# Summing a mixture of experts into its rows group by group, with combine weights spread for each group on chip, in place of one product over outputs gathered through DRAM

## The chip, the cores and the metric

The kernel runs on one core of one Trainium2 chip. The metric is the time of the core in microseconds (us), the median of three runs. All data is float32.

## What is computed

One layer of a language model on 16 sequences of 128 tokens, 192 wide: embedding with layer norm, causal linear attention, and a soft mixture of 64 experts. The change is in the last of these:

```python
logits = jnp.einsum('bmd,dnp->bmnp', xn, phin)
d = jax.nn.softmax(logits, axis=1)
b_, m_, n_, p_ = logits.shape
c = jax.nn.softmax(logits.reshape(b_, m_, n_ * p_), axis=-1).reshape(b_, m_, n_, p_)
xs = jnp.einsum('bmd,bmnp->bnpd', xn, d)
h = jax.nn.gelu(jnp.einsum('bnpd,ndh->bnph', xs, w1) + b1[None, :, None, :], approximate=False)
ys = jnp.einsum('bnph,nhd->bnpd', h, w2) + b2[None, :, None, :]
y = jnp.einsum('bnpd,bmnp->bmd', ys, c)
```

with 16 sequences (b), 128 tokens (m), 64 experts (n), p = 1, 192 features (d) and 768 hidden (h). The last line is the combine, with weights c that sum to one over the experts; d sums to one over the tokens. The weights w1 and w2 are 37.7 MB each and are read once.

## The kernel before, in words

Up to about 160 us the kernel computes embedding, attention and the slots xs; the change doesn't touch that part. Then a loop runs over 8 groups (g = 0 to 7) of 8 experts. The 128 partitions of a group's tiles hold 8 experts x 16 sequences. For each group:

- TensorE multiplies the slots by w1 (the "w1 stage", 24 products, two instructions each), ScalarE and VectorE each copy half of the result out of PSUM (`h_copied`), TensorE transposes it in 6 pieces (`h_turned`), VectorE adds b1 (`bias_added`), ScalarE applies Gelu (`act_ready`), and TensorE multiplies by w2 into PSUM bank 4 (the "w2 stage", 24 products; `w2_used`). ScalarE copies the even experts' rows (`y_low`) and VectorE the odd ones' (`y_ready`) into `y_sb[g % 2]`.
- SyncE (SP) loads the weights. There are 8 ring slots, each for a pair of experts, 4 for a group. For g from 2 on SP waits until w1 of group g - 2 is used (`w1_used`), issues four w1 loads, then waits for `w2_used` of group g - 2 and issues four w2 loads; each also waits for an earlier load, so that three or four are in flight. In the last group each w2 load is split into two halves. SP's issues are in program order, so SP always loads all of a stage before the next.
- ScalarE's DMA queue stores `y_sb` to DRAM (`slot_outputs`, groups 0 to 5). Before its work of group 6 it reads all 48 experts' outputs back at once into `slot_out`, experts on the partitions, beside whose rows b2 was copied (`b2_spread`).
- The combine weights are softmaxed by VectorE in group 1 (`SOFT` = 1), transposed by TensorE in `turn_combine` (16 transposes, since each expert appears twice, for its output and for b2), and copied to `combine_t`. The weights of the last 16 experts go through DRAM to partitions of (expert, sequence), and VectorE spreads them: `spread_weights[u]` has, in each (expert, sequence) row, the weights in that sequence's 128 columns and zeros elsewhere, so that a product with `y_sb` sums over a group's experts for one sequence.
- In `combine_early`, at the start of group 7, TensorE sums for each of the 16 sequences the 48 experts and b2 (L647) and group 6 (L648), two sequences to a bank, banks 5 to 7 in turn; VectorE adds each bank to `hidden` (L981). After group 7 come 16 products with the spread weights of group 7 (L692), 8 adds and 8 output transfers.

Most matmuls run through a helper that is line 414 (before) and 403 (changed), all transposes through line 260 (before) and 249 (changed).

Of the kernel before, what the change touches and what calls it, by code (L numbers as in the profile page):

```python
# [5 lines left out]
F32 = mybir.dt.float32  # L6
# [6 lines left out]
P = 128  # L13
B, S = 16, 128
D = 192
# [7 lines left out]
EARLY_NE = NE - 2 * G  # L23
# [19 lines left out]
def tower_kernel(nc, x, types, tok_table, pos_table, type_table, gamma, beta, wq, wk, wv, wo, phi, scale,  # L43
                 w1, b1, w2, b2, out):
    with ExitStack() as ctx:
# [15 lines left out]
        def carve(tensor, at, sizes):  # L61
# [7 lines left out]
        (slot_out, h_sb, h_t, act_t, y_sb0, y_sb1, last_weights, batch_of_row, b2_rows), end = carve(  # L69
            late, 0, [B * D, F, F, F, D, D, 2 * S, B, D])  # L70
        moe_end = end
        logit = slot_out[:, 0:B * NE].rearrange("p (b n) -> p b n", b=B)
        logit_twice = slot_out[:, B * NE:3 * B * NE].rearrange("p (b e n) -> p b e n", b=B, e=2)
        slot_out = slot_out.rearrange("p (b d) -> p b d", b=B)
# [4 lines left out]
        b2_rows = b2_rows[NE:P, :]  # L79
        last_weights = last_weights.rearrange("p (u m) -> p u m", u=2)  # L80
# [5 lines left out]
        def w2_slot(k):  # L86
            return ring[:, k * SLOT + W1C:(k + 1) * SLOT].rearrange("p (e t d) -> p e t d", e=2, t=KT2)

        spread_weights = [w1_slot(u).rearrange("p k f -> p (k f)")[:, 0:B * S].rearrange("p (b m) -> p b m", b=B)
                          for u in range(2)]  # L90
        assert B * S <= W1C
# [67 lines left out]
        b2_spread = sem("b2_spread")  # L159
# [72 lines left out]
        comb_ready = sem("comb_ready")  # L232
        comb_turned = sem("comb_turned")
        combine_ready = sem("combine_ready")
        y_stored = [sem(f"y_stored{i}") for i in range(2)]
        y_loaded = sem("y_loaded")
        rows_zeroed = sem("rows_zeroed")
        weights_stored = sem("weights_stored")
        weights_loaded = sem("weights_loaded")
        weights_spread = sem("weights_spread")  # L240
        early_combined = sem("early_combined")
        early_added = sem("early_added")
# [3 lines left out]

        y_dram = nc.dram_tensor("slot_outputs", [EARLY_NE * B, D], F32, kind="Internal").ap()
        weights_dram = nc.dram_tensor("last_combine_weights", [2 * G, B, S], F32, kind="Internal").ap()
# [16 lines left out]
        def _(sp):  # L265
# [67 lines left out]
            for c in range(NC):  # L333
                sp.wait_ge(added, c + 1)
                sp.dma_start(out[J * c:J * (c + 1)].rearrange("b m d -> m b d"),
                             hidden[:, J * c:J * (c + 1), :]).then_inc(out_stored, 16)
# [75 lines left out]
        def _(pe):  # L412
# [212 lines left out]
            def turn_combine():  # L625
                pe.wait_ge(comb_ready, 2)
                for n in range(4):
                    if n == 3:
                        pe.wait_ge(combine_ready, 1)
                    for b in range(4):  # L630
                        twice = logit_twice[:, 4 * n + b].rearrange("p e n -> p (e n)")
                        ins = turn(pe, psum[:, 5 + n % 3, b * S:(b + 1) * S], twice, P)
                    ins.then_inc(comb_turned, 1)

            def combine_early():
                pe.wait_ge(b2_spread, 1)
                pe.wait_ge(y_loaded, 16)
                pe.wait_ge(weights_spread, 2)
                pe.wait_ge(combine_ready, 4)
                pe.wait_ge(y_ready, NG - 1)  # L640
                for c in range(NC):
                    if c >= 3:
                        pe.wait_ge(early_added, c - 2)
                    for j in range(J):
                        b = c * J + j
                        to = psum[:, 5 + c % 3, j * D:(j + 1) * D]
                        pe.matmul(to, combine_t[:, b, :], slot_out[:, b, :], start=True, stop=False)  # L647
                        ins = pe.matmul(to, spread_weights[0][:, b, :], y_sb[0], start=False, stop=True)  # L648
                    ins.then_inc(early_combined, 1)

            for g in range(NG):
                i, u = g // 2, g % 2
                if g == NG - 1:
                    combine_early()
# [20 lines left out]
                if g > 0:  # L675
                    pe.wait_ge(y_ready, g)
                for t in range(KT2):
# [5 lines left out]
                    for k in range(GP):  # L683
                        ins = mm(psum[32 * k:32 * k + 32, 4, 0:2 * D], act_t[:, t, 32 * k:32 * k + 32],
                                 w2_slot(GP * u + k)[:, :, t, :], t == 0, t == KT2 - 1)
                ins.then_inc(w2_used, 1)

            pe.wait_ge(y_ready, NG)
            pe.wait_ge(early_added, NC)
            for c in range(NC):  # L690
                for j in range(J):
                    ins = pe.matmul(psum[:, c, j * D:(j + 1) * D], spread_weights[1][:, c * J + j, :], y_sb[1],  # L692
                                    start=True, stop=True)
                ins.then_inc(combined, 1)

        @block.vector
        def _(dve):
# [272 lines left out]
            def spread_last_weights():  # L970
                dve.wait_ge(weights_loaded, 16)
                step(dve.tensor_reduce(batch_of_row, ident.rearrange("p (e b) -> p b e", b=B), AX.X, ALU.add))
                for u in range(2):
                    dve.tensor_tensor(spread_weights[u], last_weights[:, u:u + 1, :].to_broadcast([P, B, S]),
                                      batch_of_row.unsqueeze(2).to_broadcast([P, B, S]), ALU.mult)\
                        .then_inc(weights_spread, 1)

            def add(c, bank, ready, done_adding):
                dve.wait_ge(ready, c + 1)
                rows = hidden[:, c * J:(c + 1) * J, :]  # L980
                dve.tensor_tensor(rows, rows, psum[:, bank, 0:J * D].rearrange("p (j d) -> p j d", j=J), ALU.add)\  # L981
                    .then_inc(done_adding, 1)

            turned_logits = psum[:, 5:7, :].rearrange("p k (b n) -> p (k b) n", n=NE)

            for g in range(NG):
                i, u = g // 2, g % 2
                if g == NG - 1:
                    for c in range(NC):
                        add(c, 5 + c % 3, early_combined, early_added)  # L990
# [19 lines left out]
                if g == NG - 2:  # L1010
                    spread_last_weights()
                dve.wait_ge(y_low, g + 1)
                dve.copy_predicated(y_sb[u], odd.to_broadcast([P, D]), psum[:, 4, D:2 * D]).then_inc(y_ready, 1)  # L1013
                if g == SOFT:
# [3 lines left out]
                    for e in range(2):  # L1018
                        dve.tensor_tensor(logit_twice[:, :, e, :], logit, rec_c.unsqueeze(2).to_broadcast([P, B, NE]),
                                          ALU.mult).then_inc(comb_ready, 1)  # L1020
                if g == SOFT + 2:

                    dve.wait_ge(comb_turned, 4)
                    dve.wait_ge(b2_loaded, 16)
                    dve.tensor_copy(slot_out[NE:P], b2_rows.unsqueeze(1).to_broadcast([NE, B, D]))\
                        .then_inc(b2_spread, 1)
                    dve.memset(slot_out[NE // 2:NE], 0.0).then_inc(rows_zeroed, 1)

# [193 lines left out]
```

## Time and profile before

| | |
|---|---|
| median of 3 runs | 330.44 us (329.15 to 331.61) |
| the profiled execution | 329.8 us, span of the trace 328.1 us |
| mean granted TensorE clock | 0.88 |
| TensorE busy | 237.1 us (72%) |
| VectorE / ScalarE / GpSimd busy | 154.1 / 102.2 / 66.9 us |
| read from and written to HBM | 80.61 MB and 2.49 MB |
| chain that ended last | DMA 37%, TensorE 33%, VectorE 11%, ScalarE 8% |

Times in the trace's rows are from the start of the span. A granted clock of 1.00 is the full 2.4 GHz, 0.50 is 1.2 GHz. Busy shares are means over parts of the program that have different limits, so the rows below are of single stretches. SPq and ACTq are the instruction queues of SyncE and ScalarE, whose DMA issues they show; a DMA runs on after its issue.

### The profile page before, as it was taken

The numbers are of one execution on the slowest core, as the hardware profiler recorded it, in microseconds if no ns is written. First come the engines' busy times: TensorE is split into PE (matmuls) and PEld (weight loads), VectorE is DVE, ScalarE is ACT, GpSimd is POOL, SyncE is SP. The second block draws the span as 40 slices with busy tenths as digits, with TensorE's granted clock in tenths as the row PEclk, the third lists the DMA queues.
The fourth block names the chain that finished last, engine by engine and source line by source line (L and its number), as shares of the span: only waits on it lengthen the run. The fifth ranks groups of instructions, "written<-read, shape, count | busy, mean of one in ns | idle before, by whom it ended". The sixth has DMA issues, their size and how long they took to land.

```text
span 328.1 us, 5436 instructions
## 1 busy us (share of the span) xinstructions
PE 237.1 (72%) x2197; PEld 150.8 (46%) x2197; DVE 154.1 (47%) x446; ACT 102.2 (31%) x227; POOL 66.9 (20%) x70
## 2 busy tenths in 40 slices
PE   2947688898989989875669875674465556179876
PEld 2936365576757667553324441221122222029525
DVE  6799657686786956653031650205200201703315
ACT  0200545658676585842231460200200201100110
POOL 4720876878516101011000000000000000000000
PEclk9985789999999999997589999856976987769979
DMA  6962185556870000059249999999999999999706
GB/s 77 266 249 84 20 296 157 206 141 210 291 298 1 2 2 2 1 215 421 91 153 410 418 424 416 416 426 402 420 425 411 419 418 382 314 421 390 286 0 192
DMA packets 23081, 83.45 MB, mean 254 GB/s; under 512 B 2736, under 2 KB 9360, under 8 KB 18896
## 3 DMA queue, kind: packets, MB, share of 16 engines
q1 hardware_dynamic: 17360, 77.78, 60.6%
q0 software_dynamic: 1920, 2.36, 3.5%
q10 hardware_dynamic: 3776, 2.97, 3.4%
q8 instruction: 17, 0.28, 0.3%
q14 instruction: 8, 0.07, 0.1%
HBM read 80.61 MB, written 2.49 MB: 253 GB/s over the span
## 4 chain that ended last, share of the span: by engine, by line
DMA 37%; PE 33%; DVE 11%; ACT 8%; issue 6%; POOL 2%; SPq 1%; POOLq 0%; DVEq 0%; ACTq 0%
DMA ring<-in_L_ffn_w_dram 35%; PE psum L414 25%; PE psum L260 3%; ACT ring L1080 3%; ACT ring L1066 2%; DVE late L733 2%; POOL late L391 2%; PE psum L692 2%; PE psum L647 2%; PE psum L648 2%; DMA late<-in_L_tok_tok_table_dram,late 1%; DVE ring L728 1%; ACT late L1089 1%; ACT ring L1068 1%; DVE late L802 1%
## 5 line engine op out<-in xcount | busy, mean ns | idle before, releaser
L414 PE MATMUL psum<-ring 128*32 128x128 f32 (+5 forms) x912 | 67.4, 334 | 12.2 <-ACT ring L1080 5.4
L414 PE MATMUL psum<-ring,late 128*32 128x384 f32 (+2 forms) x432 | 53.3, 572 | 23.2 <-DMA ring<-in_L_ffn_w_dram 18.9
L414 PEld LDWEIGHTS psum<-ring 128*32 128x32 f32 (+3 forms) x912 | 46.2, 154 | 29.8 <-issue 19.8
L414 PE MATMUL psum<-ring,slots_t 128*32 128x384 f32 x384 | 43.4, 614 | 20.5 <-DMA ring<-in_L_ffn_w_dram 19.1
L414 PEld LDWEIGHTS psum<-ring,late 128*32 128x32 f32 (+1 forms) x432 | 24.1, 141 | 47.6 <-issue 47.6
L414 PEld LDWEIGHTS psum<-ring,slots_t 128*32 128x32 f32 x384 | 16.1, 135 | 46.5 <-issue 44.8
L728 DVE SCALAR_TENSOR_TENSOR ring<-ring,late 128x512 f32<-128x512 f32 x48 | 31.4, 694 | 11.4 <-ACT ring L1080 10.2
L992 DVE COPY late<-psum 128x384 f32<-128x384 f32 x8 | 7.6, 946 | 52.9 <-PE psum L414 52.9
L414 PE MATMUL psum<-late 128*128 128x128 f32 (+1 forms) x144 | 30.1, 348 | 2.4 <-ACT late L1109 1.3
L260 PE MATMUL psum<-ident,late 128*128 128x128 f32 x120 | 20.1, 287 | 16.0 <-ACT late L1169 4.3
L1080 ACT ACTIVATE ring<-psum 128x512 f32<-128x512 f32 x48 | 26.1, 595 | 14.0 <-PE psum L414 14.0
L1169 ACT COPY late<-psum 128x384 f32<-128x384 f32 x8 | 7.6, 950 | 71.4 <-PE psum L414 71.4
L1013 DVE COPY_PREDICATED late<-odd,psum 128x192 f32<-128x192 int32 x8 | 3.0, 372 | 57.1 <-ACT late L1188 57.1
L414 PEld LDWEIGHTS psum<-late 128*128 128x128 f32 x144 | 23.4, 222 | 6.2 <-issue 2.0
L260 PEld LDWEIGHTS psum<-ident,late 128*128 128x128 f32 x120 | 13.5, 142 | 24.8 <-ACT late L1169 7.5
L391 POOL TENSOR_TENSOR late<-late 128x4 f32<-128x4 f32 (+2 forms) x9 | 13.2, 1465 | 54.4 <-DVEq L956 54.3
L260 PE MATMUL psum<-ident,ring 128*128 128x128 f32 (+2 forms) x81 | 12.9, 288 | 8.4 <-DVE ring L802 3.8
L1188 ACT COPY late<-psum 128x192 f32<-128x192 f32 x8 | 2.6, 319 | 51.6 <-PE psum L414 51.6
L360 POOL DMA_INDIRECT late<-in_L_tok_tok_table_dram,late x16 | 16.5, 1033 | 9.2 <-issue 4.3
L1118 ACT COPY slots_t<-psum 64x96 f32<-64x96 f32 x32 | 10.2, 320 | 16.5 <-PE psum L414 15.9
L260 PEld LDWEIGHTS psum<-ident,ring 128*128 128x128 f32 (+2 forms) x81 | 9.7, 156 | 11.3 <-issue 7.8
L368 POOL DMA_INDIRECT late<-pos_type_table,late x8 | 13.8, 1719 | 1.9 <-issue 1.7
(116 smaller groups left out, 252.2 us busy)
## 6 DMA issues: line engine op xcount, KB each, us to landing
ring<-in_L_ffn_w_dram SPq DMA_DIRECT2D x59, 1152.0 KB, 11.5
ring<-in_L_ffn_w_dram SPq DMA_DIRECT2D x8, 576.0 KB, 6.0
out_dram<-hidden SPq DMA_DIRECT2D x8, 192.0 KB, 2.0
late<-in_L_ffn_w_dram SPq DMA_DIRECT2D x1, 1152.0 KB, 13.5
slot_outputs<-late ACTq DMA_DIRECT2D x6, 96.0 KB, 6.5
late<-slot_outputs ACTq DMA_DIRECT2D x1, 576.0 KB, 9.1
late<-in_L_tok_tok_table_dram,late POOLq DMA_INDIRECT x16, 3.4
ring<-in_L_tok_type_table_dram SPq DMA_DIRECT2D x1, 192.0 KB, 4.1
```

Of the source, the lines that this page charges most:

```text
L260: return pe.transpose(to, of, ident[0:rows, 0:rows])
L360: pool.indirect_dma_start(out=emb[:, k % NB, j, :], out_offset=None, in_=tok_table, in_offset=bass.IndirectOffsetOnAxis(ap=idx[:, 0, k * J ...
L368: pool.indirect_dma_start(out=emb[:, k % NB, j, :], out_offset=None, in_=pos_type, in_offset=bass.IndirectOffsetOnAxis(ap=idx[:, 1, k * J ...
L391: pool.tensor_tensor(rs[:, lo:hi], var[:, lo:hi], neg_half[:, lo:hi], ALU.pow).then_inc(power_ready, 1)
L414: return pe.matmul(to, of, by, start=start, stop=stop, skip_group_check=True)
L647: pe.matmul(to, combine_t[:, b, :], slot_out[:, b, :], start=True, stop=False)
L648: ins = pe.matmul(to, spread_weights[0][:, b, :], y_sb[0], start=False, stop=True)
L728: dve.scalar_tensor_tensor(out=p, in0=p, scalar=1.0, in1=mask.unsqueeze(1).to_broadcast([P, 4, S]), op0=ALU.add, op1=ALU.mult).then_inc(ma ...
L992: dve.tensor_copy(h_sb[:, :, P // 2:P].rearrange("p t c -> p c t"), psum[:, 1, 0:F // 2].rearrange("p (c t) -> p c t", t=KT2)).then_inc(h_ ...
L1080: act.activation(p, psum[:, 2 * part:2 * part + 2, 0:2 * S], ACT.Square, bias=1.0, scale=0.25)\
L1118: act.copy(slots_t[DB * e:DB * (e + 1), :, :, B * e + J * c + j], part[:, e])\
L1169: act.copy(h_sb[:, :, 0:P // 2].rearrange("p t c -> p c t"), psum[:, 0, 0:F // 2].rearrange("p (c t) -> p c t", t=KT2)).then_inc(h_copied, 1)
```

## The change

Every group is now summed on its own. `wide` (in SBUF, the place of `slot_out`) holds one group's spread weights for all 16 sequences. VectorE writes it in `spread_weights(g)` straight from the transposed weights `weight_rows`, whose rows are (expert, sequence) already since `by_expert` is written in that order, so 8 transposes take the place of 16. `combine(g)` is 16 products of 128 rows by 192 columns for each group, and VectorE adds the banks to `hidden` after each group. b2 comes in as two products at the head of the w2 stage (`add_b2`), with a 0/1 matrix `expert_rows` that VectorE copies out of the identity per group (`choose_experts`); the w2 products then accumulate. The DRAM tensors `slot_outputs` and `last_combine_weights` and all transfers on them go. SP's loads are unchanged but for the output's wait count.

```diff
-            def combine_early():
-                pe.wait_ge(b2_spread, 1)
-                pe.wait_ge(y_loaded, 16)
-                pe.wait_ge(weights_spread, 2)
...
+                pe.wait_ge(combine_ready, 1)
+                for g in range(NG):
+                    ins = turn(pe, psum[:, 5 + g // 4, (g % 4) * S:(g % 4 + 1) * S], by_expert[:, g * P:(g + 1) * P], P)
...
+            def combine(g):
+                pe.wait_ge(spread_ready, g + 1)
+                pe.wait_ge(y_ready, g + 1)
+                if g == 0:
+                    pe.wait_ge(rows_kept, 2)
                 for c in range(NC):
+                    n, bank = g * NC + c, c if g == NG - 1 else 5 + c % 3
+                    if g == NG - 1:
+                        pe.wait_ge(added, g * NC)
+                    elif n >= 3:
+                        pe.wait_ge(added, n - (2 if c > 2 else c))
                     for j in range(J):
+                        ins = mm(psum[:, bank, j * D:(j + 1) * D], wide[:, J * c + j, :], y_sb[g % 2], j == 0, True)
+                    ins.then_inc(combined, 1)
+
+            def add_b2(g):
+                pe.wait_ge(experts_ready, g + 1)
+                for e in range(2):
+                    ins = mm(psum[:, 4, e * D:(e + 1) * D], expert_rows[0:NE, :], b2_rows, e == 0, False)
+                ins.then_inc(b2_added, 1)
...
+                if SOFT < g < NG - 1:
+                    combine(g - 2 if g == SOFT + 1 else g - 1)
+                if g == 0:
+                    pe.wait_ge(b2_loaded, 16)
+                else:
                     pe.wait_ge(y_ready, g)
+                add_b2(g)
...
+                if g == SOFT + 1:
+                    combine(g - 1)
+
+            combine(NG - 1)
...
+            def spread_weights(g):
...
+                    dve.wait_ge(combined, g * NC)
+                dve.tensor_tensor(wide, weight_rows[:, g:g + 1, :].to_broadcast([P, B, S]),
+                                  batch_of_row.unsqueeze(2).to_broadcast([P, B, S]), ALU.mult).then_inc(spread_ready, 1)
...
-                    act.dma_start(slot_out[0:EARLY_NE], y_dram.rearrange("(n b) d -> n b d", b=B))\
-                        .then_inc(y_loaded, 16)
...
-                if g < NG - 2:
-                    act.wait_ge(y_ready, g + 1)
-                    act.dma_start(y_dram[g * P:(g + 1) * P, :], y_sb[u]).then_inc(y_stored[u], 16)
```

On TensorE, w2 of group 6 and the start of combine_early behind it, before (`y_loaded` is the read of `slot_outputs`; a row is one product or a run of equal ones; the pair of L647 and L648 comes 16 times, then follows w1 of group 7):

```order
L414 MATMUL psum<-ring,late 32x384 [waits w2_loaded0_2,w2_loaded0_3,w2_loaded0_1,act_ready,w2_loaded0_0,y_ready]
L414 MATMUL psum<-ring,late 32x384 x15
L414 MATMUL psum<-ring,late 32x384 [waits act_ready]
L414 MATMUL psum<-ring,late 32x384 x7
L647 MATMUL psum<-late,combine_t 128x192 [waits combine_ready,weights_spread,y_ready,y_loaded,b2_spread]
L648 MATMUL psum<-late,ring 128x192
```

and at the same place now (a pair of products for each bank, 8 times, the later pairs with a wait for `added` too):

```order
L403 MATMUL psum<-ring,late 32x384 [waits w2_loaded0_2,w2_loaded0_3,w2_loaded0_1,act_ready,w2_loaded0_0,y_ready]
L403 MATMUL psum<-ring,late 32x384 x15
L403 MATMUL psum<-ring,late 32x384 [waits act_ready]
L403 MATMUL psum<-ring,late 32x384 x7
L403 MATMUL psum<-late 128x192 [waits added,y_ready,spread_ready]
L403 MATMUL psum<-late 128x192
```

Between w2 of group 6 and w1 of group 7 there were 32 products and are now 16, which no longer wait for a transfer.

On TensorE in group 6, from w1 to the first w2 product, before:

```order
L414 MATMUL psum<-ring,slots_t 32x384 [waits w1_loaded2,w1_loaded3,w1_loaded1,w1_loaded0]
L414 MATMUL psum<-ring,slots_t 32x384 x23
L260 MATMUL psum<-ident,late 128x128 [waits h_copied]
L260 MATMUL psum<-ident,late 128x128 x5
L414 MATMUL psum<-ring,late 32x384 [waits w2_loaded0_2,w2_loaded0_3,w2_loaded0_1,act_ready,w2_loaded0_0,y_ready]
```

and now, as far as the first products of the combine of group 5:

```order
L403 MATMUL psum<-ring,slots_t 32x384 [waits w1_loaded2,w1_loaded3,w1_loaded1,w1_loaded0]
L403 MATMUL psum<-ring,slots_t 32x384 x23
L249 MATMUL psum<-ident,late 128x128 [waits h_copied]
L249 MATMUL psum<-ident,late 128x128 x5
L403 MATMUL psum<-late 128x192 [waits added,y_ready,spread_ready]
L403 MATMUL psum<-late 128x192
```

The 16 products of the combine of group 5 and the 2 for b2 stand ahead of the w2 products of group 6; groups 3 to 5 read alike, group 2 has one combine ahead of w2 and one behind.

On VectorE a group (3 to 6) now reads as follows; before, the two b1 rows (L1000) were followed by the predicated copy (L1013) but for the spreading of the last weights in group 6:

```order
L999 COPY late<-psum 128x64x6 [waits w1_used]
L1007 TENSOR_TENSOR late<-psum,b_t 128x512 [waits h_turned]
L1007 TENSOR_TENSOR late<-psum,b_t 128x256 [waits h_turned]
L988 TENSOR_TENSOR hidden<-hidden,psum 128x384 [waits added,combined] x8
L970 TENSOR_TENSOR late<-combine_t,late 128x2048 [waits combined]
L1026 COPY_PREDICATED late<-odd,psum 128x192 [waits y_low]
L977 COPY late<-ident 64x128 [waits b2_added]
```

Eight adds and one spread of the weights stand between the b1 rows and the copy of y, and one small copy behind it.

## Rows read from the trace of the kernel before

**Rows 1.** The page, moved bytes in 40 equal slices of the span
```profile
GB/s 77 266 249 84 20 296 157 206 141 210 291 298 1 2 2 2 1 215 421 91 153 410 418 424 416 416 426 402 420 425 411 419 418 382 314 421 390 286 0 192
```
**Rows 2.** Timeline of TensorE: start, us, line, operation, count, [idle before and its cause]
```profile
195.43 4.08 PE L414 MATMUL psum<-ring,late 128*32 128x384 f32 x48
...
249.43 6.75 PE L414 MATMUL psum<-ring,slots_t 128*32 128x384 f32 x48 [5.63 <-DMA ring<-in_L_ffn_w_dram]
...
272.19 5.62 PE L414 MATMUL psum<-ring,slots_t 128*32 128x384 f32 x48 [5.34 <-DMA ring<-in_L_ffn_w_dram]
278.88 0.87 PE L260 MATMUL psum<-ident,late 128*128 128x128 f32 x6 [1.07 <-DVE late L992]
287.96 6.26 PE L414 MATMUL psum<-ring,late 128*32 128x384 f32 x48 [8.21 <-DMA ring<-in_L_ffn_w_dram]
```
**Rows 3.** Windows: stretch, length, engines' busy times, PEclk, DMA share, GB/s
```profile
250.00:255.00 5.00, 5.00 (x36) 1.79 (x32) 0.00 (x0) 0.00 (x0) 0.00 (x0) 0.51 1.02 415
275.00:280.00 5.00, 3.68 (x38) 1.44 (x30) 1.38 (x2) 0.94 (x1) 0.00 (x0) 0.96 1.11 302
280.00:285.00 5.00, 0.00 (x0) 0.00 (x0) 4.97 (x5) 0.94 (x2) 0.00 (x0) 0.72 0.93 302
285.00:290.00 5.00, 2.04 (x16) 0.81 (x20) 0.40 (x1) 0.00 (x0) 0.00 (x0) 0.50 1.02 424
...
300.00:305.00 5.00, 5.00 (x33) 5.00 (x32) 2.13 (x4) 0.00 (x0) 0.00 (x0) 1.00 1.04 385
```
**Rows 4.** DMA from 272 to 288 us: ScalarE's queue (packets, MB, share), issues
```profile
q10 hardware_dynamic: 141, 0.64, 19.8%
...
late<-slot_outputs ACTq DMA_DIRECT2D x1, 576.0 KB, 9.1
```
**Rows 5.** The chain that ended last, in order of time: start, us, what
```profile
272.07 15.65 DMA ring<-in_L_ffn_w_dram
287.96 6.30 PE psum L414 x48
...
295.15 0.56 PE psum L647 x2
...
305.79 4.05 PE psum L414 x48
...
313.08 5.69 PE psum L414 x48
...
319.57 5.48 PE psum L692 x32
325.08 0.55 DVE hidden L981
```
**Rows 6.** Timeline of SyncE's DMA issues, and one issue's time to landing
```profile
218.08 8.32 SPq L285 DMA_DIRECT2D ring<-in_L_ffn_w_dram  x4
226.44 14.75 SPq L282 DMA_DIRECT2D ring<-in_L_ffn_w_dram  x4
241.29 8.38 SPq L285 DMA_DIRECT2D ring<-in_L_ffn_w_dram  x4
...
298.91 0.37 SPq L289 DMA_DIRECT2D ring<-in_L_ffn_w_dram  x1
...
304.89 0.37 SPq L289 DMA_DIRECT2D ring<-in_L_ffn_w_dram  x1
...
ring<-in_L_ffn_w_dram SPq DMA_DIRECT2D x1, 576.0 KB, 6.0
```
**Rows 7.** The page, DMA issues: the stores of the groups' outputs, KB each, us to landing
```profile
slot_outputs<-late ACTq DMA_DIRECT2D x6, 96.0 KB, 6.5
```
**Rows 8.** Timeline of ScalarE and VectorE: copies, spreads, the first add
```profile
194.22 2.03 ACT L1181 COPY combine_t<-psum 128x512 f32<-128x512 f32 x4
...
280.91 4.49 DVE L974 TENSOR_TENSOR ring<-late 128x2048 f32<-128x2048 f32 x2
...
296.73 0.55 DVE L981 TENSOR_TENSOR hidden<-hidden,psum 128x384 f32<-128x384 f32 x1 [1.72 <-PE psum L648]
```

More of the change, by code:

```diff
@@ L231, in tower_kernel @@
         exp_c_ready = sem("exp_c_ready")
-        comb_ready = sem("comb_ready")
-        comb_turned = sem("comb_turned")
         combine_ready = sem("combine_ready")
[L235 to L242, printed above, removed]
+        combine_turned = sem("combine_turned")
+        rows_kept = sem("rows_kept")
+        experts_ready = sem("experts_ready")
+        b2_added = sem("b2_added")
+        spread_ready = sem("spread_ready")
         combined = sem("combined")
@@ L684, in _ @@
                         ins = mm(psum[32 * k:32 * k + 32, 4, 0:2 * D], act_t[:, t, 32 * k:32 * k + 32],
-                                 w2_slot(GP * u + k)[:, :, t, :], t == 0, t == KT2 - 1)
+                                 w2_slot(GP * u + k)[:, :, t, :], False, t == KT2 - 1)
                 ins.then_inc(w2_used, 1)
[L688 to L694, printed above, removed]
+                if g == SOFT + 1:
+                    combine(g - 1)
+            combine(NG - 1)
         @block.vector
@@ L988, in _ @@
                 if g == NG - 1:
-                    for c in range(NC):
-                        add(c, 5 + c % 3, early_combined, early_added)
+                    add(g - 1)
                 dve.wait_ge(w1_used, g + 1)
@@ L1009, in _ @@
                                       ALU.subtract).then_inc(log_c_ready, 1)
-                if g == NG - 2:
-                    spread_last_weights()
+                if g == SOFT + 1:
+                    spread_weights(0)
+                    add(0)
+                    spread_weights(1)
+                elif g > SOFT + 1:
+                    if g < NG - 1:
+                        add(g - 1)
+                    spread_weights(g)
                 dve.wait_ge(y_low, g + 1)
                 dve.copy_predicated(y_sb[u], odd.to_broadcast([P, D]), psum[:, 4, D:2 * D]).then_inc(y_ready, 1)
+                if g + 1 < NG:
+                    choose_experts(g + 1)
                 if g == SOFT:
@@ L1017, in _ @@
                     step(dve.reciprocal(rec_c, den_c))
[L1018 to L1027, printed above, removed]
-            dve.wait_ge(early_added, NC)
-            for c in range(NC):
-                add(c, c, combined, added)
+                    dve.tensor_tensor(by_expert.rearrange("p (n b) -> p b n", b=B), logit,
+                                      rec_c.unsqueeze(2).to_broadcast([P, B, NE]), ALU.mult)\
+                        .then_inc(combine_ready, 1)
+                if g == SOFT + 1:
+                    add(1)
+                    spread_weights(2)
+            add(NG - 1)
         @block.scalar
```

96 lines of the change are left out of this document (34 added, 62 removed).

## The prediction, made before the changed kernel ran

> **What bounds the kernel now.** I read the views in this order. First the slices of the page: from the twentieth of 40 slices on (about 168 us) the transfers run at 400 to 426 GB/s, with a dip to 314, until they stop at about 309 us [rows 1]. So from 168 us the second half of the kernel streams the 64 experts' weights, and the engines keep up. Then the timeline of TensorE: every w1 and w2 product of groups 3 to 6 starts after an idle time that a weight transfer ended [rows 2]. I read the time at which such a product starts as the arrival of its weights. From w1 of group 5 (249.43 us) to w1 of group 6 (272.19) two stages' weights arrive, 11.4 us each. The exception is the next one, w2 of group 6: 272.19 to 287.96 us, 15.8 us long. In that stretch the rate falls to 302 GB/s over 10 us against 415 beside it [rows 3], and the read of `slot_outputs` (576 KB) is in flight, whose queue takes 19.8% of 16 us of the engines' time [rows 4].
>
> Last the chain that ended last [rows 5]. It leaves the stream at 287.72 us and then is pure compute: w2 of group 6 (6.30 us), the copies of y, combine_early (295.15 to 305.79 us), w1 of group 7 (4.05 us), then copies, transposes and Gelu, w2 of group 7 (5.69 us, ends at 318.77), the last combine (5.48 us) and the output. The weights of group 7 were there long before: SP's issue at 298.91 us waits for the last of w1, and the last half of w2, issued at 304.89, landed 6.0 us later, at 310.9 [rows 6], while w2 began only at 313.08. So two things set the end: how early the stream delivers group 6, and what TensorE does between w2 of group 6 and w2 of group 7.
>
> **Term 1, the stream gets shorter.** Six stores of 96 KB and one read of 576 KB of `slot_outputs` go [rows 4, 7], and the store and load of the last weights (16 experts x 16 sequences x 128 x 4 bytes, 128 KB each). Five y stores and both weight transfers lie ahead of the read: 0.49 + 0.26 MB, at 418 GB/s 1.8 us; with the sixth store 2.0 us. The read: the interval is 15.8 us where 11.4 is usual, so 4.4 us. Bounds for it: its bytes alone at 418 GB/s (a middle value among the slices), 1.4 us; its queue's time, 0.198 x 16 = 3.2 us; the whole excess, 4.4. The rates say the same as the excess: the missing (415 - 302) GB/s over 10 us are 1.1 MB, 2.7 us, and the read's own bytes add 1.4, together 4.1; right after it the rate is 424 GB/s, so nothing is caught up [rows 3]. I take 4.3, between the two. Sum 6.3 us: the stream delivers w2 of group 6 at 281.7, w1 of group 7 at 292.6, the last half of w2 at 304.6 us.
>
> The Trainium skill, page "DMA: Bandwidth & Descriptors", section "Why small descriptors are slow (HBM only)", gives a fixed overhead of about 3 cycles a packet beside one cycle for 32 bytes. For pieces of 768 bytes that is 27 cycles where 24 would do, so by this page the read would cost an estimated 1.5 us and not 4.3, and the stream would be 3.5 us shorter instead of 6.3. The dip measured here is deeper than this rule allows for.
>
> **Does the stream still run unhindered?** SP loads a slot only after the group two before has used it. TensorE now does 16 more products of 128x192 per group. One costs 5.48 / 16 = 0.34 us [rows 5] and in combine_early 10.64 / 32 = 0.33, so a combine is 5.3 us; the b2 products, 2 x 0.33 = 0.65 us. Group 2 is the worst, having two combines. Before, w2 of group 2 starts at 195.43 us [rows 2]. Now the weights' rows must first be copied (two copies of 0.5 us, a quarter of 2.03 each) and spread (2.25 us, half of 4.49) [rows 8], so combine(0) starts at about 198, w2 ends at 208.1, combine(1) at 214.3, w1 of group 3 at 218.4, combine(2) at 225.7, w2 of group 3 at 230.4, w1 of group 4 at 234.5, combine(3) at 241.8, w2 of group 4 at 246.6. By then it waits for data again (w1 of group 5, 249.43 less 2). Against SP: the load issued at 218.08 needs w2 of group 2 (10 us of slack), the one at 226.44 needs w1 of group 3 (8), the one at 241.29 needs w2 of group 3 (11) [rows 6]. Less than 2 us of that is taken by the stream running ahead. So I cost the 80 extra products, 26 us of TensorE, at nothing up to group 5: its waits for weights cover them. Without the cover each combine would cost 5.3 us.
>
> VectorE gets per group 8 adds of 0.55 us [rows 5] and one spread of 2.25 us. In combine_early the four products of a bank take 1.3 us from 295.15, and the add starts at 296.73, 0.3 us after them [rows 5, 8]. With two products a bank, 0.65 us, the first add then runs from 0.95 to 1.5 us, and TensorE wants that bank back, three banks on, at 1.95 us: no stall. The spread of g runs before the copy of y of g, but beside w2 of g, which takes 4.1 us or more. The b2 products stand ahead of the wait for Gelu (1.3 us idle there), so they hide in groups 0, 1 and 7. ScalarE loses four DMA issues' waits, worth nothing.
>
> **Term 2, the tail.** w1 of group 6 starts at 270.2 (272.19 less 2.0) and ends at 275.8; transposes end 1.9 us later at 277.8 [rows 2]; combine(5) runs to 283.1, past the arrival at 281.7: 1.4 us of it isn't hidden. b2 to 283.8. w2 of group 6: 6.3 us before, after 8 us of idleness at a granted clock of 0.50; now TensorE has worked almost without a pause since 277, as in combine_early (granted clock 1.00) after which w1 took 4.05. I take 4.1: to 287.9. Bounds 4.1 and 6.3. The Trainium skill, "TensorE: Matmul & The Clock Gate", Part 1, says that the throttled state is the default and activity releases it; the rows of this trace agree. y, 0.95 us: 288.8. combine(6) 5.3: 294.1 (before: 10.64, since combine_early also multiplied the b2 rows and 48 experts; w1 of group 7 landed at 292.6, so that is no wait). w1 4.05: 298.1. Copies to Gelu 3.2: 301.4. w2 5.7 as before: 307.1; by the transfers its second half can start at 304.6 and takes 2.1 to 2.8, so 306.7 to 307.4. Both paths meet there. Before it was 318.77: 11.7 us less. After it nothing changes: same 16 products, adds and stores.
>
> **Sum.** 4.3 + 2.0 from the stream, 5.3 from half of combine_early, 2.2 from w2 of group 6 at full clock, less 1.4 (combine(5) in the way), less 0.7 (b2): 11.7. The profiled execution took 329.8 us around its span of 328.1; the median of the three runs is 330.44. Against the median: 318.8 us.
>
> **Rivals.**
> - *The read costs the stream only its bytes* (the dip came from something else and stays). Shift 3.4 instead of 6.3 us: last weights at 307.5, w2 of group 7 ends at 309.9, 8.9 us less, 321.6 us. For it: 141 packets of that queue should not halve the rate for 10 us. Against: it is the only stage that is long. Or w2 of group 6 remains at 6.3 us: 309.3, 320.9 us. Together 0.18.
> - *The transfer was hidden anyway*, the stream ends when it ended: last half at 310.9, w2 ends at 313.7, 5.1 us less, 325.3 us. The transfers' share near full for 140 us speaks against it. 0.07.
> - *Slower: TensorE becomes the bound through its clock.* In this trace it falls to 0.50 in stretches that follow idleness [rows 3]. If the added products ran at 1.2 GHz, a combine takes 10.6 us, w1 and w2 8.2 each, and the chain from 277.8 gives combine(5) 288.4, b2 and w2 297.9, combine(6) 309.5, w1 317.7, w2 of group 7 329.1: 10.4 us more, 341 us. It decides once some 12 of the 25 us of full-clock work in that chain are at half clock. Against it: the more work, the fewer pauses, and combine_early had 1.00 from its first us. 0.04, with a small part for a VectorE wait that holds each bank.
> - *No change that can be measured*: 0.03, where gains and a partly slow clock cancel.
>
> **Numbers.** My forecast has 0.68. Its own range: w2 of group 6 up to 1.5 us slower, 0.5 us less where w2 of group 7 is at full clock too, run spread of 1.2 us: 316 to 321. The 8-in-10 range adds the first rival and its margin: 315.8 to 323.5. Faster by over 1% (about what a measurement of this kernel can tell from no change) 0.93, within 1% 0.03, slower 0.04.
>
> **What would show it.** Right: the arrival of w2 of group 6 within 12 us of w1 of group 6, no 300 GB/s slices before the end; last weights at about 304.6; 16 products between w2 of group 6 and w1 of group 7 in 5.3 us; the stages of groups 3 and 4 late, but SP's issues 23 us apart per pair as before; clock near 1.00 from 277 us on. Wrong: a wait of SP for TensorE on a load, a combine over 6 us, or a dip that remains without the read.

## The result, and the profile after

The changed kernel takes 319.59 us (median of four runs, 319.03 to 321.10) against 330.16 us of the kernel before in the same four rounds: a ratio of 0.968, with a 95% interval of 0.965 to 0.971. The forecast was 318.8 us, range 315.8 to 323.5. The profiled execution took 319.5 us, its span is 317.8 us, 10.3 less than before. (In all ratios here a run that lies over 1.5% above the fastest of its own kernel is left out; that is one run of e12, 323.84 us.)

| | before | after |
|---|---|---|
| span of the trace | 328.1 us | 317.8 us |
| TensorE busy | 237.1 us (72%) | 256.3 us (81%) |
| VectorE busy | 154.1 us | 189.5 us |
| mean granted TensorE clock | 0.88 | 0.93 |
| read / written, HBM | 80.61 / 2.49 MB | 79.89 / 1.77 MB |

So TensorE and VectorE do more work, 19 and 35 us, and the kernel is faster. The moved bytes in 40 slices, from the page of the changed kernel:

```profile
GB/s 77 269 231 121 12 231 143 314 53 297 152 423 48 2 0 2 3 5 385 354 7 281 415 413 426 411 419 425 406 421 417 410 423 416 412 423 408 384 89 200
```

In the row of before [rows 1] there is a 382 and a 314 behind the even stretch; here nothing below 406 stands between the start of the stream and its last two slices. The timeline of TensorE (start, us, line, operation, count, idle before and its cause), from group 4 on:

```profile
247.94 4.08 PE L403 MATMUL psum<-ring,slots_t 128*32 128x384 f32 x48 [1.37 <-DMA ring<-in_L_ffn_w_dram]
253.08 0.87 PE L249 MATMUL psum<-ident,late 128*128 128x128 f32 x6 [1.06 <-DVE late L999]
253.79 6.21 PE L403 MATMUL psum<-late 128*128 128x192 f32 x36
259.93 4.08 PE L403 MATMUL psum<-ring,late 128*32 128x384 f32 x48
270.51 6.54 PE L403 MATMUL psum<-ring,slots_t 128*32 128x384 f32 x48 [6.50 <-DMA ring<-in_L_ffn_w_dram]
278.14 0.88 PE L249 MATMUL psum<-ident,late 128*128 128x128 f32 x6 [1.08 <-DVE late L999]
278.85 6.21 PE L403 MATMUL psum<-late 128*128 128x192 f32 x36
284.99 4.08 PE L403 MATMUL psum<-ring,late 128*32 128x384 f32 x48
289.95 5.44 PE L403 MATMUL psum<-late 128*128 128x192 f32 x32 [0.89 <-issue]
295.32 4.08 PE L403 MATMUL psum<-ring,slots_t 128*32 128x384 f32 x48
300.46 0.87 PE L249 MATMUL psum<-ident,late 128*128 128x128 f32 x6 [1.06 <-DVE late L999]
301.27 0.92 PE L403 MATMUL psum<-late 64*128 64x192 f32 x4
302.66 5.77 PE L403 MATMUL psum<-ring,late 128*32 128x384 f32 x48 [0.47 <-ACT late L1175]
309.31 5.44 PE L403 MATMUL psum<-late 128*128 128x192 f32 x32 [0.88 <-issue]
```

Each row of 36 is a combine and the two b2 products (two instructions per product), 6.2 us. In [rows 2] w2 of group 6 began at 287.96 us and took 6.26; here it begins at 284.99 and takes 4.08. From its end to the start of w1 of group 7 there were 11.5 us [rows 5], now 6.3. The issues of SyncE show the stream:

```profile
225.66 14.13 SPq L271 DMA_DIRECT2D ring<-in_L_ffn_w_dram  x4
239.89 8.31 SPq L274 DMA_DIRECT2D ring<-in_L_ffn_w_dram  x4
248.24 14.12 SPq L271 DMA_DIRECT2D ring<-in_L_ffn_w_dram  x4
262.45 8.30 SPq L274 DMA_DIRECT2D ring<-in_L_ffn_w_dram  x4
270.80 14.14 SPq L271 DMA_DIRECT2D ring<-in_L_ffn_w_dram  x4
285.07 14.51 SPq L278 DMA_DIRECT2D ring<-in_L_ffn_w_dram  x8
```

From the w1 loads of group 6 (248.24) to the first half-load of group 7 (285.07) 36.8 us pass. I call this the **stream interval**. In the kernel before it is 290.98 - 249.72 = 41.3 us:

```profile
249.72 14.25 SPq L282 DMA_DIRECT2D ring<-in_L_ffn_w_dram  x4
...
290.98 14.27 SPq L289 DMA_DIRECT2D ring<-in_L_ffn_w_dram  x8
```

It compares kernels without the shift of a microsecond or two with which the stream starts from one execution to the next. It is one value per trace, and not free of scatter: the changed order of work without any read (the changed kernel, e8, e9, e11, e12) gives 36.8 to 37.2 us, but e10 gives 38.4, in the slowest of its five executions and with no 5 us window of that stretch under 408 GB/s. So a difference of 1.5 us between two single traces is at the edge of what this measure tells.

### The profile page after: what moved, and what is told of

Read it like the earlier page. It is cut to its first block, busy times and chain, and to the rows that moved or that the text cites. A ratio compares the mean times of both kernels' runs of the same rounds, so it can differ in the third digit from the quotient of the medians.

```text
span 317.8 us, 5906 instructions
## 1 busy us (share of the span) xinstructions
PE 256.3 (81%) x2381; PEld 177.7 (56%) x2381; DVE 189.5 (60%) x505; ACT 101.2 (32%) x225; POOL 67.8 (21%) x70
## 3 DMA queue, kind: packets, MB, share of 16 engines
HBM read 79.89 MB, written 1.77 MB: 257 GB/s over the span
## 4 chain that ended last, share of the span: by engine, by line
PE 36%; DMA 33%; DVE 12%; ACT 8%; issue 6%; POOL 2%; SPq 1%; POOLq 0%; DVEq 0%; ACTq 0%
PE psum L403 33%; DMA ring<-in_L_ffn_w_dram 31%; PE psum L249 3%; ACT ring L1088 3%; ACT ring L1074 2%; DVE late L727 2%; POOL late L380 2%; DMA late<-in_L_tok_tok_table_dram,late 2%; DVE ring L722 1%; ACT late L1097 1%; DVE late L796 1%; ACT ring L1076 1%; DVE late L911 1%; ACT combine_t L1107 1%; DVE late L999 1%
## 5 line engine op out<-in xcount | busy, mean ns | idle before, releaser
L403 PE MATMUL psum<-late 128*128 128x192 f32 (+3 forms) x432 | 81.8, 340 | 8.2 <-DVE late L970 4.0
L403 PEld LDWEIGHTS psum<-late 128*128 128x128 f32 (+1 forms) x432 | 71.1, 203 | 15.8 <-issue 7.3
L403 PE MATMUL psum<-ring,late 128*32 128x384 f32 (+2 forms) x432 | 45.4, 489 | 1.8 <-ACT late L1175 1.8
L403 PE MATMUL psum<-ring,slots_t 128*32 128x384 f32 x384 | 37.5, 544 | 9.3 <-DMA ring<-in_L_ffn_w_dram 7.9
L988 DVE TENSOR_TENSOR hidden<-hidden,psum 128x384 f32<-128x384 f32 x64 | 35.5, 554 | 9.5 <-PE psum L403 4.4
L403 PEld LDWEIGHTS psum<-ring,late 128*32 128x32 f32 (+1 forms) x432 | 21.5, 125 | 21.0 <-issue 21.0
L403 PEld LDWEIGHTS psum<-ring,slots_t 128*32 128x32 f32 x384 | 14.2, 121 | 30.6 <-issue 28.9
L249 PE MATMUL psum<-ident,late 128*128 128x128 f32 x112 | 19.1, 288 | 14.9 <-DVE late L999 5.4
L249 PEld LDWEIGHTS psum<-ident,late 128*128 128x128 f32 x112 | 12.7, 142 | 23.5 <-DVE late L999 8.9
L970 DVE TENSOR_TENSOR late<-combine_t,late 128x2048 f32<-128x2048 f32 x8 | 18.3, 2285 | 1.4 <-ACT combine_t L1183 1.4
```

The source lines that it names most:

```text
L249: return pe.transpose(to, of, ident[0:rows, 0:rows])
L403: return pe.matmul(to, of, by, start=start, stop=stop, skip_group_check=True)
L970: dve.tensor_tensor(wide, weight_rows[:, g:g + 1, :].to_broadcast([P, B, S]), batch_of_row.unsqueeze(2).to_broadcast([P, B, S]), ALU.mult) ...
```

## The experiments

The runs take the forecast's terms one at a time: the transfers (e1 to e6), half of combine_early (e7), the clock (e8). The last four ask what is left.

**e1: all traffic put back.** The changed kernel, with stores, read and weights' transfers at their old places.

```diff
+                if g == NG - 2:
+                    for k in range(2):
+                        act.wait_ge(y_stored[k], 16 * (NG // 2 - 1))
+                    back = y_dram.rearrange("(n b) d -> n b d", b=B)
+                    for k in range(KT1):
+                        act.dma_start(free_slots[:, k, :, :].rearrange("n q c -> n (q c)"),
+                                      back[:, 4 * k:4 * k + 4, :].rearrange("n b d -> n (b d)")).then_inc(ghost_read, 16)
+                    act.dma_start(free_late, back[:, 12:16, :]).then_inc(ghost_read, 16)
...
+                if g < NG - 2:
+                    act.wait_ge(y_ready, g + 1)
+                    act.dma_start(y_dram[g * P:(g + 1) * P, :], y_sb[u]).then_inc(y_stored[u], 16)
```

> The changed kernel with all the traffic of the kernel before put back (six stores of the groups' outputs, the read of 576 KB at the start of group 6, the weights' store and load), but nobody uses what is read; the read lands in free columns of the same 48 partitions. My theory (the stream is shortened by 6.3 us): w2 of group 6 arrives about 15.8 us after w1 of group 6, the last half of w2 lands about 6 us later than in the changed kernel (near 311 us), w2 of group 7 ends near 313.7 instead of 308.4: 5.3 us more, about 325 us. Rival 'only the bytes' (3.4 us): near 322 us. Rival 'the transfers were hidden anyway': no change, 319.6 us.

Measured: 323.93 us, ratio to before 0.979 (0.974 to 0.984). That is 4.3 us more than the changed kernel by the medians, 3.6 by the two ratios. TensorE's timeline now shows waits for weights three times in the tail:

```profile
289.62 4.08 PE L413 MATMUL psum<-ring,late 128*32 128x384 f32 x48 [1.68 <-DMA ring<-in_L_ffn_w_dram]
...
301.32 4.08 PE L413 MATMUL psum<-ring,slots_t 128*32 128x384 f32 x48 [1.30 <-DMA ring<-in_L_ffn_w_dram]
...
313.06 2.14 PE L413 MATMUL psum<-ring,late 128*32 128x384 f32 x24 [2.26 <-DMA ring<-in_L_ffn_w_dram]
```

w2 of group 6 starts 15.4 us after w1 of group 6 (274.20), and the stream interval is 292.65 - 251.42 = 41.2 us, as before. The profiled execution was the slowest of the four (326.3 us; its stream began 1.6 us late). The median lies 1 us under my 325, but by the ratio's interval (321.9 to 325.2 us beside a before of 330.52) 322 stays open too. The stream interval, in which all of the 4.4 us are back, speaks for the theory. The range of 321.9 to 325.2 doesn't contain 319.6, so the transfers weren't hidden: in the new order of work they take back some 4 of the 10.6 us.

**e2 and e3: the read alone, into 48 or 128 partitions.** The source is an input table, so no store is needed.

```diff
-                    back = tok_table[0:(NE - 2 * G) * B, :].rearrange("(n b) d -> n b d", b=B)
...
+                    back = tok_table[0:P * 6, :].rearrange("(p r) d -> p (r d)", r=6)
+                    act.dma_start(slots_t[:, 0, 0:24, :].rearrange("p q c -> p (q c)"), back[:, 0:768]).then_inc(ghost_read, 16)
+                    act.dma_start(slots_t[:, 1, 0:12, :].rearrange("p q c -> p (q c)"), back[:, 768:1152]).then_inc(ghost_read, 16)
```

(- is e2, + is e3; both write free columns and end within the stream.)

> The changed kernel with only a read of 576 KB put back at the start of group 6, from an input table, into 48 partitions as before; nobody uses it. My theory (the read alone costs the stream 4.3 us): w2 of group 6 arrives 15.7 us after w1 of group 6, the rate falls to about 300 GB/s over 10 us, the last half lands near 309, and the kernel takes 3.3 us more than the changed one, about 323 us. Rival 'only the bytes' (1.4 us): 0.6 us more, about 320.2 us.

> The same 576 KB read at the same place, but into all 128 partitions (4.5 KB each) in place of 48 (12 KB each). If the dip comes from writing many bytes into few partitions while the weights go to all: the stream loses only its bytes, 1.4 to 1.6 us, the rate stays above 380 GB/s, about 320.3 us. If any read of a second queue disturbs the stream: as with 48 partitions, about 323 us.

Measured: 323.60 us (ratio 0.9765, 0.970 to 0.983) and 321.11 us (0.972, 0.967 to 0.977). The intervals overlap, but the traces separate the two. The windows of e2, with the read in them, and then of e3 (last columns: clock, DMA share, GB/s):

```profile
265.00:270.00 5.00, 0.00 (x0) 0.00 (x0) 0.28 (x2) 0.00 (x0) 0.00 (x0) 0.91 1.02 368
270.00:275.00 5.00, 1.67 (x12) 0.68 (x16) 0.00 (x0) 0.00 (x0) 0.00 (x0) 0.50 1.02 263
```
```profile
265.00:270.00 5.00, 0.00 (x0) 0.00 (x0) 0.48 (x2) 0.05 (x1) 0.00 (x0) 0.98 1.01 418
270.00:275.00 5.00, 2.98 (x20) 1.13 (x24) 0.00 (x0) 0.00 (x0) 0.00 (x0) 0.50 1.02 403
```

The same bytes take the rate of all transfers together from about 415 to 263 GB/s in one case and leave it above 400 in the other. The issues of e2, then of e3:

```profile
248.60 14.13 SPq L274 DMA_DIRECT2D ring<-in_L_ffn_w_dram  x4
...
289.55 14.54 SPq L281 DMA_DIRECT2D ring<-in_L_ffn_w_dram  x8
```
```profile
248.88 14.12 SPq L272 DMA_DIRECT2D ring<-in_L_ffn_w_dram  x4
...
287.19 14.43 SPq L279 DMA_DIRECT2D ring<-in_L_ffn_w_dram  x8
```

The stream interval is 40.95 us in e2 and 38.3 in e3, 4.1 and 1.5 us over the changed kernel. The read began about 8 us earlier than in the kernel before, since it waits for no store; so it fell before the arrival of w1 of group 6, and not between w1 and w2. There my expectation of e2 missed: w2 of group 6 starts 13.3 us after w1 (286.60 against 273.33), not 15.7, though the cost came as forecast.

**e5 and e6: 64 partitions, low or middle.** Is it the number of partitions, or which?

```diff
+                    back = tok_table[0:64 * 12, :].rearrange("(p r) d -> p (r d)", r=12)
+                    for k in range(KT1):
+                        act.dma_start(slots_t[P0:P0 + 64, k, 0:24, :].rearrange("p q c -> p (q c)"),
+                                      back[:, 768 * k:768 * (k + 1)]).then_inc(ghost_read, 16)
```

(P0 is 0 in e5 and 32 in e6.)

> The changed kernel with the 576 KB read into partitions 0 to 63 (9 KB each). Measure: time from SyncE's first w1 load issue of group 6 to its first half-load issue of w2 of group 7 (36.8 us in the changed kernel, 40.9 with the read into partitions 0 to 47, 38.3 with 128 partitions). Theory 'ports' (partitions p and p+32 share one port of the memory, 64 to 127 have others, so 0 to 63 reach only half of the ports; the fullest port sets the cost): 4.1 x 9/12 = 3.1 us more, 39.9. Theory 'bytes per partition': about the same value. This run is read against the next.

> The same read of 9 KB each into 64 partitions, but partitions 32 to 95. Theory 'ports': these 64 reach all ports, so the cost is that of 128 partitions, 1.5 us more, 38.3. Theory 'bytes per partition' or 'number of partitions': the same as with partitions 0 to 63, near 39.9.

Measured with one execution each, 324.39 and 318.69 us. The issues of e5, then of e6:

```profile
247.87 14.13 SPq L272 DMA_DIRECT2D ring<-in_L_ffn_w_dram  x4
...
288.12 14.54 SPq L279 DMA_DIRECT2D ring<-in_L_ffn_w_dram  x8
```
```profile
247.03 14.12 SPq L272 DMA_DIRECT2D ring<-in_L_ffn_w_dram  x4
...
285.32 14.37 SPq L279 DMA_DIRECT2D ring<-in_L_ffn_w_dram  x8
```

40.25 us and 38.3 us: 3.4 and 1.5 over the changed kernel, where "ports" said 3.1 and 1.5 and its rival the same value twice. Since one trace of this measure can be 1.5 us off, the rates beside the read have to say the same, and they do. The windows of e5, then of e6 (last column GB/s):

```profile
265.00:270.00 5.00, 0.00 (x0) 0.00 (x0) 0.00 (x0) 0.00 (x0) 0.00 (x0) 0.83 1.02 359
270.00:275.00 5.00, 3.05 (x20) 1.12 (x24) 0.00 (x0) 0.00 (x0) 0.00 (x0) 0.50 1.01 296
```
```profile
265.00:270.00 5.00, 0.06 (x4) 0.09 (x8) 0.00 (x0) 0.00 (x0) 0.00 (x0) 0.77 1.00 410
270.00:275.00 5.00, 5.00 (x36) 1.86 (x40) 0.00 (x0) 0.00 (x0) 0.00 (x0) 0.55 1.03 412
```

Same bytes, same number of partitions, same bytes in each; only their place differs, and only the low place makes the dip. Together with e2 and e3 this puts what the read of the kernel before cost beyond its bytes down to its writing into partitions 0 to 47. The Trainium skill, "SBUF — State Buffer", section "Door 1: The DMA port swizzle", gives the map by which partitions p and p + 32 share a port and p + 64 has another; by it 0 to 63 reach half of the 16 ports and 32 to 95 all. The four reads here agree with this map; that the ports are the mechanism no run shows by itself.

**e4: the kernel before without its read.**

```diff
-                pe.wait_ge(y_loaded, 16)
...
-                    act.dma_start(slot_out[0:EARLY_NE], y_dram.rearrange("(n b) d -> n b d", b=B))\
-                        .then_inc(y_loaded, 16)
```

> The kernel before without the read of the 48 experts' outputs (the products then take what lies in the tile, so the sum over these experts is left out in effect; all instructions but the one DMA stay). My theory: w2 of group 6 arrives 11.4 us after w1 and not 15.8, all that follows is TensorE's chain, so 4.3 us less than before, about 325.9 us. Rival 'only the bytes': 1.4 us less, about 328.8 us.

Measured: 326.25 us, 4.3 less than the 330.52 of before beside it (ratio 0.9885, 0.982 to 0.995). In the timeline w2 of group 6 starts 11.7 us after w1 (271.99) and not 15.8:

```profile
283.67 6.62 PE L414 MATMUL psum<-ring,late 128*32 128x384 f32 x48 [4.16 <-DMA ring<-in_L_ffn_w_dram]
```

The medians give the 4.3 that I had priced, but by the ratio's interval it could be 1.7 to 5.8 us, so the trace has to carry it: the arrival of w2 is 4.1 us nearer to that of w1. The row also shows that a shorter wait doesn't help the clock: after 4.2 us of pause the product still takes 6.6 us.

**e7: the kernel before with half of combine_early.**

```diff
-                        pe.matmul(to, combine_t[:, b, :], slot_out[:, b, :], start=True, stop=False)
-                        ins = pe.matmul(to, spread_weights[0][:, b, :], y_sb[0], start=False, stop=True)
+                        ins = pe.matmul(to, spread_weights[0][:, b, :], y_sb[0], start=True, stop=True)
```

> The kernel before with the 16 products over the 48 early experts and b2 left out (so these experts' sum is missing from the output); the read and all else stay. My theory (TensorE's chain between w2 of group 6 and w2 of group 7 sets the end, 0.33 us for each product): 5.3 us less until w2 of group 7 is ready, then the last half of w2, landing near 311, ends the wait: w2 ends near 313.7 in place of 318.8, about 5.1 us less, 325.4 us. Rival 'the stream is the bound there anyway': w1 of group 7 would not start earlier, no change.

Measured: 323.94 us, 6.1 less than the 330.05 beside it (ratio 0.981, 0.977 to 0.985). The end of the stage:

```profile
307.17 2.14 PE L414 MATMUL psum<-ring,late 128*32 128x384 f32 x24 [1.32 <-ACT late L1172]
310.24 2.14 PE L414 MATMUL psum<-ring,late 128*32 128x384 f32 x24 [0.93 <-DMA ring<-in_L_ffn_w_dram]
```

The chain gets 5.3 us shorter, the wait for the last half costs 0.9 us, but w2 of group 7 runs 2.14 + 2.14 us at the full clock where it took 5.7 before, which gives 1.4 back. I had left that out. e4 and e7 together take 4.3 + 6.1 = 10.4 us from the kernel before, about the whole gain of the change; that they add up is partly luck, since the two meet the stream's end in different ways.

**e8: TensorE kept busy in its pauses**, and b2 ahead of the transposes.

```diff
+                if g == NG - 2:
+                    pe.wait_ge(added, (NG - 3) * NC)
+                    keep_busy(26)
...
+                if g == NG - 1:
+                    keep_busy(5)
```

> The changed kernel with TensorE kept busy in its pauses by products nobody uses (26 of 128x128 ahead of w1 of group 6, 1 and 5 in group 7), and with the b2 products moved ahead of the transposes, where TensorE waits for the copies. My theory (w1 of group 6 took 6.5 us and w2 of group 7 5.8 because the clock had fallen; b2 is on the path in group 6): w1 of group 6 takes 4.1, the stretch to combine(5) is 2.4 us earlier, then the arrival of w2 of group 6 (about 282) binds; at the end the last half of w2, landing near 305, binds, and w2 of group 7 ends near 307.3 in place of 308.4: 1.1 us less than the changed kernel, about 318.4 us. Rival: the clock is not lifted by such products, or the filler delays real work: no gain or up to 1 us more.

Measured: 321.43 us (ratio 0.972, 0.968 to 0.977), 1.8 us more than the changed kernel and not 1.1 less. The interval overlaps with that of the changed kernel (0.965 to 0.971), so a loss isn't shown; the gain that I forecast lies outside it. From its timeline:

```profile
264.73 6.07 PE L403 MATMUL psum<-ident 128*128 128x128 f32 x52
271.82 4.08 PE L403 MATMUL psum<-ring,slots_t 128*32 128x384 f32 x48 [1.01 <-DMA ring<-in_L_ffn_w_dram]
...
283.37 4.08 PE L403 MATMUL psum<-ring,late 128*32 128x384 f32 x48 [0.33 <-DMA ring<-in_L_ffn_w_dram]
...
301.94 2.14 PE L403 MATMUL psum<-ring,late 128*32 128x384 f32 x24 [0.20 <-ACT late L1188]
307.50 3.62 PE L403 MATMUL psum<-ring,late 128*32 128x384 f32 x24 [3.42 <-DMA ring<-in_L_ffn_w_dram]
```

The first half of the theory holds: with filler ahead of it w1 of group 6 takes 4.08 us where it took 6.54, at a granted clock of 1.00 and not 0.50 (270 to 275 us), so the long times are the clock's. The second half fell: the saved time only makes TensorE reach the wait for the last half earlier. There it stands for 3.4 us, the clock falls to 0.50, and the second half takes 3.62 us, not 2.14. In this execution the last half also took 6.8 us to land (5.8 in the changed kernel), so part of the loss is the stream's and not the filler's.

**e9 to e12**, on one chip: is there anything left to take? e9 is the changed kernel again. e10 moves b2:

```diff
+                add_b2(g)
                 pe.wait_ge(h_copied, 2 * g + 2)
...
-                add_b2(g)
```

e11 has `combine(g)` right behind w2 of groups 3 to 5 (VectorE's adds and spreads move with it), e12 has b2 first, `CUTS = (0, 3, 5, 6)` for the last w2 loads, and 1, 5 and 4 filler products in group 7.

> The changed kernel as it is, beside the next three on one chip, so that differences of a microsecond can be read: 319.6 us, the same trace within 1.5 us.

> The changed kernel with the two b2 products moved ahead of the transposes, into the 1.1 us in which TensorE waits for the copies. My theory (in group 6 the b2 products stand on the chain, 0.7 us; in group 7 they were hidden): w2 of group 6 starts 0.7 us earlier behind combine(5), 0.7 us less than the changed kernel. Rival 'the arrival of w2 of group 6 binds': no change.

> The changed kernel with the combines of groups 3 to 5 right behind their own y, ahead of the next w1, in place of ahead of the next w2. This takes combine(5) from in front of w2 of group 6 and leaves a pause of some 5 us there. My theory (w2 of group 6 was fast because TensorE had no pause before it; the clock falls in pauses): w1 of group 6 takes about 4.1 us in place of 6.5, w2 of group 6 starts on arrival near 282 and takes about 6.2 us at 0.50, and ends 0.6 to 1 us before that of the changed kernel: at most 0.8 us less in all. Rival 'the clock doesn't depend on the pause': w2 of group 6 takes 4.1 us and w1 of group 7 starts on arrival, 2.4 us earlier, the end 1.3 us less, held by the last half.

> The changed kernel with b2 first, the last w2 loads cut in three parts (1/2, 1/3, 1/6) in place of two halves, and products nobody uses in TensorE's pauses of group 7 (1, 5 and 4 of 128x128). My theory (at the end the chain through w2 of group 7 at a low clock and the last half's landing bind together): w2 of group 7 takes about 4.1 us of work, ends near 307.3 on the changed kernel's time line in place of 308.4, 1.1 us less. Rival 'smaller pieces load more slowly': the last part lands over 1 us later, no gain.

| | median us (all runs) | ratio to before, 95% interval |
|---|---|---|
| e9, changed again | 319.78 (318.88 to 321.86) | 0.970 (0.964 to 0.976) |
| e10, b2 first | 318.31 (317.89 to 322.65) | 0.964 (0.960 to 0.968) |
| e11, combine behind y | 318.76 (318.57 to 319.80) | 0.967 (0.962 to 0.971) |
| e12, three parts | 320.37 (317.67 to 323.84) | 0.965 (0.959 to 0.971) |

All three are within what the measurement of the changed kernel leaves open. e10 has the best median, 1.5 us less than e9; four of its five runs lie at 317.9 to 318.7 and the profiled one at 322.65, so b2 first is likely a small gain, and its size is not settled. e11 didn't make the pause that it was meant to make. From its timeline:

```profile
269.13 5.44 PE L403 MATMUL psum<-late 128*128 128x192 f32 x32 [0.89 <-issue]
274.50 4.08 PE L403 MATMUL psum<-ring,slots_t 128*32 128x384 f32 x48
...
282.46 4.08 PE L403 MATMUL psum<-ring,late 128*32 128x384 f32 x48 [1.08 <-DMA ring<-in_L_ffn_w_dram]
...
293.55 4.08 PE L403 MATMUL psum<-ring,slots_t 128*32 128x384 f32 x48 [0.69 <-DMA ring<-in_L_ffn_w_dram]
...
305.44 2.14 PE L403 MATMUL psum<-ring,late 128*32 128x384 f32 x24 [2.41 <-DMA ring<-in_L_ffn_w_dram]
```

TensorE was behind in groups 4 and 5, so combine(5) only ran from 269.1 to 274.5, w1 of group 6 came after it, and the pause before w2 was 1.1 us in place of the 5 I had assumed. It says nothing against the clock. What it does show is a tail in which every stage waits for its weights: w2 and w1 and the last half. In this trace the stream binds in front of each of them. The median is 1.0 us under that of e9, less than the two intervals can tell apart. In e12 the last part was waited for 0.4 us only and w2 of group 7 still ended at 310.38 us, against 308.8 in e9 whose stream began 0.8 us earlier. Each last part is issued only when the part before it has landed; with twelve small loads in place of eight large ones the last went out at 305.8 us and landed 3.6 us later, which gave back what the shorter last part saved.

## Why the prediction was right

Point by point, by its own steps:

- **What bounds it.** Right. Stream first, then TensorE's chain; e4 moves the one, e7 the other, and each comes through. One reading was off without effect: the even stretch of [rows 1] begins with the 22nd slice, at about 172 us, not with the 20th at 168.
- **The read, 4.3 us, and the rest, 2.0.** Right in size: e4 gives 4.3, the stream interval falls by 4.4 us, and w1 of group 6 starts 1.7 us earlier (270.51 against 272.19) in an execution whose stream began 0.2 us later. The cause I had no name for; I wrote of pieces of 768 bytes and weighed a rule for small descriptors, which did not apply: the queue moved 0.64 MB in 141 packets [rows 4], 4.5 KB each. (27/24 of 1.4 us would also be 1.6 us and not 1.5, and the stream 3.6 us shorter.) e2, e3, e5 and e6 give the cause, which partitions the read wrote. The rival "only its bytes" would have been right for a read into all 128.
- **The stream runs unhindered.** Right. SyncE's issues are 22.6 us apart per group, without a wait for TensorE that wasn't there before. The backlog came as worked out: w1 of group 3 starts at 214.6 (214.3 forecast), w2 of group 4 ends at 246.6 (246.6), and it waits for data again at 247.94.
- **A combine, 5.3 us; no stall from VectorE.** Right from combine(1) on: 5.37 to 5.47 us, VectorE's eight adds in 5.04 beside it. combine(0) and b2 took 7.71 us from 197.56, about 7 for the combine alone, after a pause of 4.0 us and at a granted clock of 0.70 (195 to 200 us). The forecast had named a combine over 6 us as a sign of being wrong, and had priced it at full clock. It cost next to nothing: combine(1) didn't have to wait for the y of group 2, as I had assumed, so that w1 of group 3 started only 0.3 us late, and the waits for weights took up the rest.
- **The tail.** Forecast and measured: combine(5) and b2 end 283.8 / 285.0, w2 of group 6 takes 4.1 / 4.08, combine(6) starts 288.8 / 289.95, w1 of group 7 294.1 / 295.32, w2 of group 7 301.4 / 302.66 and ends 307.1 / 308.43. After that 9.4 us as before.
- **What was missed by 1.3 us.** The step "w1 of group 6 ends at 275.8": it started 0.3 us later than forecast and took 6.5 us, where I had kept the 5.6 of before. The added combine(4), b2 and w2 of group 5 end at 264.0 us, the pause before w1 is 6.5 us and not 5.3, and the granted clock was 0.50 from 270 to 275 us. The length of the pause alone doesn't explain it: w1 of group 6 took 5.74 us after 7.0 us in e1 and 5.35 after 9.0 in e2. In the forecast's sum the term that was too small is the 2.1 us for combine(5) and b2. In e8 and e11, where TensorE was waiting, w2 of group 6 arrived at 282.1 us on the changed kernel's time (an estimate: 283.37 and 282.46, less how much later their streams ran, 1.3 and 0.3), and here it started at 284.99, so 2.9 us weren't hidden. The late end of w1 is what left so much of combine(5) in the open. Most of the rest is the stream, 282.1 for the forecast's 281.7.
- **The clock, 2.2 us.** The value was right (6.26 to 4.08), and e8's filler shows that the clock is its cause for the w1 stage. For w2 of group 6 itself no run made the pause with all else the same; e4 and e7, where the pause is there, have 6.6 and 6.2 us, and all runs of the changed order have 4.08. What the clock costs varies from one execution to the next: the same kernel in e9 took 6.88 us for w1 of group 6 and 4.34 for w2 of group 7, where the changed kernel took 6.54 and 5.77 and the forecast has 5.6 and 5.7. That the 5.7 was met to a tenth is luck of one trace.
- **The slower rival** did not come: TensorE got 19 us more work, and the mean clock rose from 0.88 to 0.93.

## What to carry to other kernels

A transfer beside a saturated stream can cost more than its bytes, by where it writes: here about its bytes into all 128 partitions or into 32 to 95, and three times that into partitions 0 to 47. Work moved into an engine's waits can be free twice: it is hidden, and the work behind it may find the clock up, as w2 of group 6 did in every run of the new order. When two chains meet near the end, shortening one brings little; find the one that all stages wait for, here the weights' stream, before filling the other's pauses.

## What was not expected of the hardware

- Which partitions a read writes changes what it costs beside a stream, at the same number of partitions too: 576 KB into 0 to 47 cost 4.1 us, into 0 to 63 3.4, into 32 to 95 1.5 and into all 128 1.5 (the stream interval, one execution each, with a scatter of up to 1.5 us without a read). The rates beside the read fell to 263 and 296 GB/s in the first two and stayed at 403 and 412 in the others. Its bytes at 418 GB/s are 1.4 us.
- A wait in front of the last half costs more than itself. After waits of 2.3 to 3.4 us the 24 instructions behind it took 2.14 us in e1 and e11, but 3.72 in e2, 3.16 in e5, 3.62 in e8 and 3.84 in e10, and in e5 the final combine took 7.29 us in place of 5.44. The rows don't say what decides between the two.
- The same transfers don't always land alike: the last half took 5.8 us in the changed kernel and 6.8 in e8. Differences of about a microsecond at the end of such a stream need several executions.
